# Gated cross-attention block: 11 warm-up products, loads paced by the scores, pick rows without zeros, own semaphores for gates and biases

### Which function is being tuned?

```python
def xattn(q, k, v):            # q = layernorm(x), k = v = ctx, heads of 32 columns
    w = einsum('bhnd,bhmd->bhnm', qh, kh) / sqrt(32)
    w = softmax(w * mask + NEG * (1 - mask))      # |n - m| <= 128
    return einsum('bhnm,bhmd->bhnd', w, vh)       # heads joined again
def ffn(x, w1, b1, w2, b2):
    h = relu(x @ w1.T + b1)                       # 512 -> 2048
    return f16(f8(h) @ f8(w2).T + f16(b2))        # 2048 -> 512
x = x + tanh(g_xattn) * xattn(layernorm(x), ctx, ctx)
x = x + tanh(g_ffn) * ffn(layernorm(x), w1, b1, w2, b2)
```

### What was edited?

Warm-up goes from 24 to 11 products, and three larger ones on `ident16` are put between the first transposes (BETWEEN). The pick rows in memory have 8 rows in place of 32; the other 24 rows of each key tile are zeroed on chip, two tiles by VectorE and two by GpSimd. SyncE issues x and ctx of blocks 0 and 1, ctx of block 2 and two pick tiles ahead of the slots, the rest in slots named in LOADS_AT once that slot's score is done; x of block 1 waits for ctx of block 0 rather than block 1. The first four tiles of w1 are loaded 7 slots ahead of their use. Keys of block 2 are transposed two slots earlier. ScalarE copies the third rows of keys 0 and 1 in slots 1 and 4 and not ahead of slot 0. Gates, b1 and b2 have a semaphore each, waited for where each is first used.

```diff
--- before.py
+++ after.py
@@ -70,15 +70,19 @@
 KT_AT = -24
 K_HI_AT, K_LO_AT = KT_AT - 6, KT_AT - 5
 Q_LATER = {1: 11, 2: 8}
+K_LATER = {2: -2}
+THIRD_AT = {0: 1, 1: 4}
 
 FFN_AT = HEADS * (HALF - 1) + XT_AT + 2
 FFN1_RATE, FFN2_RATE = 8, 4
 
-WARM_UP = 24
+WARM_UP = 11
 FILLED = range(4, 16)
 LAST_SPLIT = 352
+BETWEEN = {(0, 0): 0, (0, 4): 1, (1, 0): 0, (1, 4): 2}
 SPREAD = 9
-W1_AT, W1_STEP = 12, 4
+W1_AT, W1_STEP, W1_AHEAD = 12, 4, 7
+LOADS_AT = (1, 11, 16, 19)
 W2_AT, W2_STEP = FFN_AT - 4, 2
 BULK_AT, BULK_STEP = 16, 8
 
@@ -91,7 +95,7 @@
 
 def key_due(t, at, blocks):
 
-    return [n for n in range(K_DIRECT, blocks) if t == at + HEADS * n]
+    return [n for n in range(K_DIRECT, blocks) if t == at + HEADS * n + K_LATER.get(n, 0)]
 
 
 def query_due(t, at, blocks):
@@ -228,8 +232,10 @@
         m_bank = bank("m_bank")
 
 
-        consts_ready, small_in = sem("consts_ready"), sem("small_in")
+        consts_ready, gates_in = sem("consts_ready"), sem("gates_in")
+        b1_in, b2_in = sem("b1_in"), sem("b2_in")
         ones_ready, nmax_ready = sem("ones_ready"), sem("nmax_ready")
+        picks_cleared = sem("picks_cleared")
         picks_landed = [sem(f"picks_landed{i}") for i in range(BLK)]
         gates_ready, b2_ready = sem("gates_ready"), sem("b2_ready")
         x_landed = [sem(f"x_landed{n}") for n in range(BLOCKS)]
@@ -372,27 +378,26 @@
 
         @block.sync
         def _(sp):
-            sp.dma_start(x1_of(0), x_rows[0]).then_inc(x_landed[0], 16)
-            sp.dma_start(ctx_of(0), ctx_rows[0]).then_inc(ctx_landed[0], 16)
-            for n in range(1, BLK):
+            def load_x(n):
+                sp.dma_start(x1_of(n), x_rows[n]).then_inc(x_landed[n], 16)
+
+            def load_ctx(n):
                 sp.dma_start(ctx_of(n), ctx_rows[n]).then_inc(ctx_landed[n], 16)
-                if n == 1:
-                    sp.wait_ge(ctx_landed[n], 16)
-                sp.dma_start(x1_of(n), x_rows[n]).then_inc(x_landed[n], 16)
-                if n == 1:
-                    for kb in range(2):
-                        sp.dma_start(keys[ROWS:P, kb, :, :], picks).then_inc(picks_landed[kb], 16)
-                elif n == 2:
-                    for kb in range(2, BLK):
-                        sp.dma_start(keys[ROWS:P, kb, :, :], picks).then_inc(picks_landed[kb], 16)
-
-            for i, gate in enumerate((g_xattn, g_ffn)):
-                sp.dma_start(gates[:, i:i + 1], gate.rearrange("(a n) -> a n", a=1).broadcast_to([P, 1])).then_inc(small_in, 16)
-            sp.dma_start(b1_sb[:], b1t).then_inc(small_in, 16)
-            sp.dma_start(norm2[:, 1, :], b2.rearrange("(a n) -> a n", a=1).broadcast_to([P, D])).then_inc(small_in, 16)
+
+            def load_picks(kb):
+                sp.wait_ge(picks_cleared, kb + 1)
+                sp.dma_start(keys[ROWS:ROWS + 2 * GRP, kb, :, :], picks).then_inc(picks_landed[kb], 16)
+
+            load_x(0)
+            load_ctx(0)
+            load_ctx(1)
+            sp.wait_ge(ctx_landed[0], 16)
+            load_x(1)
+            load_ctx(2)
+            load_picks(0)
+            load_picks(1)
 
             for t in CLOCK:
-
                 for n in key_due(t, KT_AT + 2, BLOCKS):
                     if n >= K_DIRECT:
                         sp.wait_ge(k_packed, n - K_DIRECT + 1)
@@ -414,6 +419,22 @@
                                 at = 2 * DH * odd
                                 sp.dma_start(to[rows], packed_q[at:at + rows.stop - rows.start]).then_inc(q_rows[n % QUERIES], 16)
 
+                if t in LOADS_AT:
+                    sp.wait_ge(scores_done, t + 1)
+                if t == LOADS_AT[0]:
+                    load_picks(2)
+                    load_picks(3)
+                    load_x(2)
+                if t == LOADS_AT[1]:
+                    load_ctx(3)
+                if t == LOADS_AT[2]:
+                    load_x(3)
+                if t == LOADS_AT[3]:
+                    for i, gate in enumerate((g_xattn, g_ffn)):
+                        sp.dma_start(gates[:, i:i + 1], gate.rearrange("(a n) -> a n", a=1).broadcast_to([P, 1])).then_inc(gates_in, 16)
+                    sp.dma_start(b1_sb[:], b1t).then_inc(b1_in, 16)
+                    sp.dma_start(norm2[:, 1, :], b2.rearrange("(a n) -> a n", a=1).broadcast_to([P, D])).then_inc(b2_in, 16)
+
                 for n in range(BLK, BLOCKS):
                     if t == BULK_AT + BULK_STEP * (n - BLK):
                         sp.dma_start(ctx_of(n), ctx_rows[n]).then_inc(ctx_landed[n], 16)
@@ -421,8 +442,10 @@
                         sp.dma_start(x1_of(n), x_rows[n]).then_inc(x_landed[n], 16)
 
                 for f in range(FT):
-                    if t == max(0, W1_AT + W1_STEP * (f - W1_STAGES) + 2):
-                        if f >= W1_STAGES:
+                    if t == W1_AT + W1_STEP * f - W1_AHEAD:
+                        if f < W1_STAGES:
+                            sp.wait_ge(scores_done, t + 1)
+                        else:
                             sp.wait_ge(w1_lo_done, 2 * (f - W1_STAGES + 1))
                         sp.dma_start(w1_stage(f), w1t[f]).then_inc(w1_landed[f % W1_STAGES], 16)
 
@@ -460,6 +483,12 @@
                                     pattern=[[-1, 3 * P]], channel_multiplier=1).then_inc(consts_ready, 1)
             nc.gpsimd.memset(ones[:], 1.0).then_inc(ones_ready, 1)
             nc.gpsimd.memset(nmax[:], 0.0).then_inc(nmax_ready, 1)
+
+            pool.wait_ge(nmax_ready, 1)
+            for kb in range(2, BLK):
+                pool.wait_ge(picks_cleared, kb)
+                nc.gpsimd.memset(keys[ROWS:P, kb, :, :].rearrange("p h t -> p (h t)").bitcast(F32), 0.0).then_inc(picks_cleared, 1)
+            pool.wait_ge(picks_cleared, BLK)
 
             def k_lo(n):
 
@@ -553,22 +582,26 @@
             act.wait_ge(q_odd, 1)
             nc.scalar.activation(both(queries[2 * DH:3 * DH, 0], SECOND), both(queries[0:DH, 0], SECOND),
                                  ACT.Copy).then_inc(q_rows[0], 16)
-            for n in range(K_DIRECT):
-                act.wait_ge(k_even, n + 1)
-                act.wait_ge(k_odd, n + 1)
-                nc.scalar.activation(both(keys[2 * DH:3 * DH, n], SECOND), both(keys[DH:2 * DH, n], SECOND),
-                                     ACT.Copy).then_inc(k_rows[n], 16)
 
             for t in CLOCK:
+
+                for n in range(K_DIRECT):
+                    if t == THIRD_AT[n]:
+                        act.wait_ge(k_even, n + 1)
+                        act.wait_ge(k_odd, n + 1)
+                        nc.scalar.activation(both(keys[2 * DH:3 * DH, n], SECOND), both(keys[DH:2 * DH, n], SECOND),
+                                             ACT.Copy).then_inc(k_rows[n], 16)
 
                 for s in range(HALVES):
                     for f in range(FT):
                         if t == ffn1_done_at(s, f) + 1:
                             act.wait_ge(ffn1_done, s * FT + f + 1)
+                            if s == 0 and f == 0:
+                                act.wait_ge(b1_in, 16)
                             nc.scalar.activation(hq[:, f, s % 2, :], f_bank[(f + 1) % 2][:, 0:HALF * P], ACT.Relu,
                                                  bias=b1_sb[:, f:f + 1], saturate=False).then_inc(hq_done, 1)
-                if t == 12:
-                    act.wait_ge(small_in, 64)
+                if t == 27:
+                    act.wait_ge(gates_in, 32)
                     nc.scalar.activation(tg[:], gates[:], ACT.Tanh).then_inc(gates_ready, 1)
 
                 for n, g, u in unit(t, ONES_LAG + 1, BLOCKS):
@@ -655,6 +688,8 @@
                 dve.wait_ge(odd, n + 1)
                 nc.vector.tensor_copy(both(keys[2 * DH:3 * DH, n], pairs), both(keys[DH:2 * DH, n], pairs)).then_inc(done, by)
 
+            for kb in range(2):
+                nc.vector.memset(keys[ROWS:P, kb, :, :].rearrange("p h t -> p (h t)").bitcast(F32), 0.0).then_inc(picks_cleared, 1)
             dve.wait_ge(x_landed[0], 16)
             nc.vector.bn_stats(stats1[:, 0, :], x1_of(0)).then_inc(stats1_done, 1)
             dve.wait_ge(stats1_done, 1)
@@ -695,8 +730,8 @@
                         ).then_inc(q_packed, 1)
                 if t == 0:
                     dve.wait_ge(consts_ready, 8)
-                if t == 14:
-                    dve.wait_ge(small_in, 64)
+                if t == 38:
+                    dve.wait_ge(b2_in, 16)
                     nc.vector.tensor_copy(b2_q[:], norm2[:, 1, :]).then_inc(b2_ready, 1)
 
                 for n in due(t, OUT_COPY_AT):
@@ -996,6 +1031,10 @@
                     transpose_pairs(early_bank("qT", n, pairs), q_split[:, n], pairs).then_inc(q_done, 1)
                 pe.wait_ge(k_lo, n + 1)
                 transpose_pairs(early_bank("kT", n, pairs), k_split[:, n], pairs).then_inc(k_done, 1)
+                for _ in range(BETWEEN[n, pairs.start]):
+
+                    nc.tensor.matmul(s_bank[1][:], ident16[:], ident16[:].unsqueeze(1).broadcast_to([P, 4, P]),
```

(3 more changed lines are left out.)

### What did one profiled run look like?

The page is one execution under the profiler, slowest core; times in us unless marked ns, Lnnn a source line. Parts: engine busy times, 40 slices in busy tenths (PEclk is TensorE's granted clock), DMA queues, the critical chain, the costliest instruction groups (busy, mean ns, idle before and its releaser), DMA issues.

```text
span 239.0 us, 6716 instructions; the slowest of 8 cores (237.0 to 239.0 us)
## 1 busy us (share of the span) xinstructions
PE 222.6 (93%) x2568; PEld 166.3 (70%) x2568; DVE 148.2 (62%) x463; ACT 156.3 (65%) x428; POOL 89.3 (37%) x143
## 2 busy tenths in 40 slices
PE   6949898999859999999999999999999999999995
PEld 6915355555638898787568888875788886588863
DVE  2497788888757459677997795479747403800004
ACT  3494879587796777997678888887778631033310
POOL 6421789479458546574421222224121110000000
PEclk9997999999997999999999999999999999999999
DMA  5694778826835564255013200000110000110002
GB/s 132 158 224 137 168 184 205 224 97 188 171 100 179 143 182 123 73 146 166 0 47 109 71 4 0 3 3 0 47 45 3 4 0 3 44 44 3 0 0 88
DMA packets 12335, 21.01 MB, mean 88 GB/s; under 512 B 2256, under 2 KB 2512, under 8 KB 12304
## 3 DMA queue, kind: packets, MB, share of 16 engines
q1 hardware_dynamic: 12304, 20.60, 31.6%
HBM read 13.38 MB, written 2.10 MB: 65 GB/s over the span
## 4 chain that ended last, share of the span: by engine, by line
PE 78%; DVE 10%; ACT 6%; issue 4%; POOL 0%; DVEq 0%; POOLq 0%
PE f_bank L918 34%; PE f_bank L937 9%; PE o_bank L965 8%; PE t_bank L1021 7%; PE s_bank L1063 6%; PE f_bank L989 3%; PE m_bank L897 3%; DVE masked L771 2%; PE m_bank L873 2%; ACT probs_t L598 2%; PE f_bank L982 1%; ACT xt_hi L621 1%; ACT masked L609 1%; PE s_bank L1048 1%; DVE stats L814 1%
## 5 line engine op out<-in xcount | busy, mean ns | idle before, releaser
L771 DVE CUSTOM_DVE_ANT_0 masked<-s_bank,mask 128x256 f32<-128x256 f32 (+1 forms) x128 | 61.6, 487 | 24.1 <-PE s_bank L1063 21.3
L598 ACT ACTIVATE probs_t<-t_bank 128x256 f32<-128x256 f32 (+1 forms) x128 | 54.7, 434 | 7.6 <-PE t_bank L1021 7.1
L568 ACT ACTIVATE hq<-f_bank,b_sb 128x256 fp8e4<-128x256 f32 x64 | 30.3, 473 | 38.8 <-PE f_bank L918 38.7
L488 POOL TENSOR_SCALAR_AFFINE_SELECT probs_t<-probs_t 128x512 f32<-128x512 f32 x48 | 30.9, 658 | 63.6 <-ACT probs_t L598 63.4
L609 ACT ACTIVATE masked<-masked,nbias 128x256 f32<-128x256 f32 (+1 forms) x80 | 44.2, 553 | 0.6 <-DVE nbias L771 0.6
L1063 PE MATMUL s_bank<-keys,queries 96*128 96x256 f16 (+1 forms) x128 | 39.2, 306 | 5.5 <-DVE nmax L771 2.9
L1021 PE MATMUL t_bank<-queries,keys 128*128 128x128 f16 x320 | 39.7, 222 | 2.7 <-ACT queries L602 1.6
L918 PE MATMUL f_bank<-xt_hi,w_hi 128*128 128x256 f16 x256 | 39.0, 275 | 0.1
L918 PE MATMUL f_bank<-xt_lo,w_hi 128*128 128x256 f16 x256 | 38.9, 275 | 0.0
L918 PE MATMUL f_bank<-xt_hi,w_lo 128*128 128x256 f16 x256 | 38.9, 275 | 0.0
L1021 PEld LDWEIGHTS t_bank<-queries,keys 128*128 128x128 f16 x320 | 23.9, 99 | 18.4 <-ACT probs_t L598 7.1
(11 more groups left out here) (111 smaller groups left out, 288.4 us busy)
## 6 DMA issues: line engine op xcount, KB each, us to landing
w_raw<-in_L_ffn_w SPq DMA_DIRECT2D x16, 256.0 KB, 3.3
y<-in_L_ffn_w SPq DMA_DIRECT2D x16, 256.0 KB, 2.9
x<-in_x SPq DMA_DIRECT2D x8, 256.0 KB, 4.4
ctx_sb<-in_ctx SPq DMA_DIRECT2D x8, 256.0 KB, 4.1
queries<-packed_q SPq DMA_DIRECT2D x14, 128.0 KB, 2.4
out_y<-y SPq DMA_DIRECT2D x7, 256.0 KB, 2.0
keys<-packed_k SPq DMA_DIRECT2D x12, 128.0 KB, 2.6
queries<-packed_q SPq DMA_DIRECT2D x14, 64.0 KB, 2.3
```

The source lines that it names most:

```text
L488: nc.gpsimd.affine_select(out=corner, in_=corner, compare_op=ALU.is_ge, fill=0.0, base=0, pattern=[[0, GRP], [-1 if before else 1, P]], ch ...
L568: nc.scalar.activation(hq[:, f, s % 2, :], f_bank[(f + 1) % 2][:, 0:HALF * P], ACT.Relu, bias=b1_sb[:, f:f + 1], saturate=False).then_inc( ...
L598: nc.scalar.activation(probs_t[:, u % PROBS, h % GRP, 0:width * P], tile[:, 0:width * P], ACT.Exp, scale=SCALE).then_inc(expt_done, 1)
L771: nc.vector.tensor_tensor_reduce(masked[:, m % 3, 0:width * P], tile[:, 0:width * P], mask[:, col:col + width * P], scale, BIG, ALU.add, A ...
```

### How long did it take before?

| | us |
|---|---|
| median of 3 runs | 240.95 (240.23 to 241.0) |
| profiled execution, its own time | 240.75 |
| its span on the slowest core (core 4) | 239.0 |
| PE busy | 222.6 (93%) |
| ACT busy | 156.3 (65%) |
| DVE busy | 148.2 (62%) |
| POOL busy | 89.3 (37%) |

### What was predicted before the run?

It took PE, busy 93% of the span, to set the end once heads run. From 240.95 it took 1.9 for the earlier first score and 0.5 for the first slots: 238.55, rounded to 238.6 us, range 237.2 to 240.5.

### What happened to the run time?

Change in run time: +2.8%.

| | before | after |
|---|---|---|
| median | 240.97 us (240.23 to 241.48, 4 runs) | 247.5 us (246.47 to 248.61, 4 runs) |
| ratio | | 1.0284, 95% interval 1.0236 to 1.0332 |
| profiled execution: time, span | 240.75, 239.0 | 248.39, 246.7 |
| spans of the eight cores | 237.0 to 239.0 | 237.3 to 246.7 |

The kernel became 2.8% slower. The cores, which agreed within 2 us, now differ by 9.

A forecast was written before the change was run, and what follows sets the result against it.

The forecast's parts named there:

- The start: Warm-up to first score: data, not warm-up, release the transposes; first score at about 11.5, 1.9 us earlier.
- the 11 products: Shortened warm-up on PE: eleven products at 0.335 us each take 3.69 us and end at 6.06.
- 2.96: Time in us kept from transposes to first score, mostly DVE copies, taken as 13.38 - 10.42.
- A delay at the start carries through nearly in full: Once heads run, PE, busy 93% of the span, sets the end, so a first-score delay reaches it nearly whole.
- the sum: Whole kernel: 240.95 - 1.9 for the earlier first score - 0.5 for the first slots = 238.55 us.
- loads no longer crowd the packed rows: First slots: given 0.5 us together with ScalarE's key copies between heads and block 2's keys two slots earlier.
- the way to 241.5: Slower side: clock falls sooner and longer after idle, thin PE work, plus load waits; gives back 3 us; slower chance 0.07.
- late x and weights add waits: Slower side: loads tied to scores bring waits; not sized alone, part of the 3 us given back.

### Why was the prediction wrong?

**The main cause.** The new places of the loads. Taken as the distance from the kernel before in the same session, the changed kernel stands at +6.5 us (247.5), and with every load put back and the rest of the change kept at -3.4 (238.06): the places of the loads cost 10 us. Two of them do most of it. The larger is the group of gates, b1 and b2, issued in slot 19 right ahead of the query rows of block 2: with that group alone moved ahead of slot 0 the kernel stood at +0.9 (242.25), 5.6 less. The smaller is w1, whose second piece, due in slot 9, stood in SyncE's queue behind eight issues of packed rows: with w1 alone on its old schedule it stood at +4.5 (245.16), 2.1 less. Moving x and ctx ahead alone gave nothing (+6.8, 248.12), with w1 still late at the same heads. The two parts add to 7.7 of the 10; the other 2.3 show only when the loads are put back together. With x, ctx, the pick tiles, gates, b1 and b2 ahead of slot 0 the kernel stood at +1.0 (241.69), and w1 on its old schedule as well brought it to -3.4: there w1 is worth 4.4 and not 2.1. Put back alone it saves less, because ctx of block 3 is late at the same place (ScalarE waited 0.9 to 1.8 us for it on every core, heads 16 to 20 took 4.5 us where 3.0 is undisturbed), and heads 28 to 32, behind slot 19, took 9.8 us in place of 8.5.

**The start: right in its order, close in size.** The prediction said that data and not warm-up would release the transposes, that two memsets on GpSimd of about 1.1 us each would move the reciprocal root 0.9 us, and that the first score would come at about 11.5, 1.9 us earlier. The memsets took 1.95 us together, the root moved from 5.07 to 5.83, and the first score came at 11.72, 1.66 earlier on the slowest core. The 1.9 us are those of the slowest core, which started late before the change; in the median of the cores the first score came 1.2 us earlier (12.9 and 11.7). One term was mis-sized: the 11 products, 22 instructions, took 5.06 us and not 3.69, as the mean of the 24 products before, 0.335 us, mixes slow and fast ones. Before the change the instructions started 0.21 us apart up to about 7.4 us and 0.11 apart after it, and the clock record of that core begins at 7.49 us, with 1.00. Warm-up ended at 7.43, and the low query parts of the first half were ready only after that, so it did not show in the time. From the first transposes to the first score it took 3.4 us and not 2.96.

**"A delay at the start carries through nearly in full": borne out in a kernel whose loads keep up, and the sum in part by luck.** With the old places of the loads the kernel took 238.06 us, 1.5% (0.8 to 2.2) less than before, inside the predicted 237.2 to 240.5 and 0.5 from the predicted 238.6. Head 127 started 2.5 us earlier there than before (medians 178.4 and 180.9), close to the 2.4 of the sum. But its terms were not those of the prediction: the start gave 1.2 in place of 1.9, and heads 0 to 20 gave another 1.5, of which heads 32 to 44 took 0.3 back, where the prediction had 0.5 for all of this.

**The step that failed: the paced loads, which the sum counted as a gain.** The prediction gave them a place among what brings 0.5 us ("loads no longer crowd the packed rows"), and a share in the way to 241.5 ("late x and weights add waits"). Neither was sized, and they cost 10 us. For w1 the trace before had the numbers: there SyncE issued the eight packed rows of slots 9 and 10 from 21.41 to 26.67 us:

```profile
21.41 2.71 SPq L415 DMA_DIRECT2D queries<-packed_q  x4
24.17 2.50 SPq L405 DMA_DIRECT2D keys<-packed_k  x4
...
28.22 0.32 PE L1063 MATMUL s_bank<-keys,queries 96*128 96x384 f16 x1 [0.68 <-DMA keys<-packed_k]
```

The change puts them all ahead of the second piece of w1. With 3.3 us from issue to landing, the median of the w1 loads, that piece would land at 30.0, where head 16, ahead of which ScalarE splits it, started at 28.2 on that core. For the gates, b1 and b2 it had only a hint: at the start the gates, 0.5 KB each, and b1, 8 KB, took 5.4 to 5.7 us to landing and b2 6.5, nearly as long as the 256 KB loads of x and ctx around them (6.1 to 6.9), with nothing urgent behind them.

**How the loads of slot 19 hold up a core.** The queue gets two broadcasts of one number to 128 partitions, 256 packets of 4 bytes, then b1 and b2. On the slowest core the DMA share over 34 to 36 us was 0.02:

```profile
32.00:34.00 2.00, 2.00 (x23) 1.31 (x19) 0.64 (x3) 0.42 (x2) 1.32 (x3) 0.50 0.16 47
34.00:36.00 2.00, 2.00 (x26) 0.95 (x22) 1.46 (x4) 1.30 (x4) 0.00 (x0) 0.75 0.02 0
```

Everything issued after them landed late: b1, b2, an x and a w1 block after 6.3 to 9.6 us, and then the query rows of block 2 after up to 7.6, where 2.5 is usual. From there the wait went to DVE, which must not overwrite its one buffer of packed queries (3.15 us), to the copy of the values and the minima behind it in DVE's order, and to PE (2.01 us). The Trainium skill, page "DMA: Bandwidth & Descriptors", section "Queues, rings and completion order", says that all DMAs issued by one sequencer share one ring on each of the 16 DMA engines, which consume their descriptors in ring order. The trace agrees: from 33 to 36 us no packet of 2048 bytes started, with b2, an x and a w1 block issued by 34.1. The same page of the Trainium skill, section "Specifications", puts the least size for full rate at 512 bytes; here 4-byte packets ran at 30 to 68 in a microsecond for all engines together, while each took 7 ns by its record, so the engines stood between them and not in them. Four of the eight cores had this still stretch, for 3.2 to 4.1 us.

The gates are the smaller part of it. With only them moved to the front the still stretch was gone but the kernel took 245.91 us (+4.4), 2.1 less than the changed kernel, and heads 28 to 32 took 6.6 us, where all three kinds moved gave 5.1 and +0.9. The larger part, 3.5 us, comes with b1 and b2, another 128 packets of 64 bytes and 256 KB right ahead of the same query rows; which of the two it is no run shows. In the changed kernel itself a core on which 326 packets of 4 bytes started within two microseconds still took 8.2 us for heads 28 to 32.

**What else was a candidate.** The order of the packed rows: with keys of block 2 back in their old slot and the loads still paced the kernel took 247.69 us; the wait moved from heads 16 to 20 to heads 0 to 16. The clock: the prediction's way to the slower side had PE's idle start and thin work lower it. It did fall, to 0.57 over 14 to 18 us on the slowest core, where before the change it was at 0.61 over 18 to 22 us, the same cost at another place; the kernel with all loads put back has the same short warm-up and is faster than before. It fell again to 0.52 after PE had waited two microseconds for ScalarE at 27 to 29 us, so there it followed a wait and did not cause it. After the waits around 45 us it fell once more. On that core the clock record has 0.50 from 28.2 to 35.0 us, in heads 16 to 24, and from 45.3 to 55.5, in heads 28 to 36, so part of what these heads lose is the clock; with the fall at 14.5 that makes 20.5 us at 0.50 in the first 60, where the slowest core before the change had 3.4. No run separates this part from the waits that it followed. The page "TensorE: Matmul & The Clock Gate" of the Trainium skill, section "HAM oscillation — how this bites in real kernels", tells of the same order of events, PE kept waiting for data and its clock falling with that; the 0.52 behind that wait agrees.

**Left open.** Why the gates' packets ran slower in slot 19 (30 to 68 in a microsecond on the slowest core) than ahead of the slots before the change (118 and 195 in two neighbouring ones on that kernel's slowest core, beside full-size packets). On another core of the same execution they ran at 82 and 244. That the eight cores read the same few bytes is true of both. How the 3.5 us divide between b1 and b2. And what the pick tiles of blocks 2 and 3 give by themselves, which went ahead of slot 0 only together with x and ctx.

### What carries over to other kernels?

When loads are moved later, list for the queue, in its order, what stands ahead of each load with a near deadline, and add up issue times (0.33 to 0.6 us for most loads here, and 6.1 us for the eight packed rows together) and landings. Put small loads that nobody waits for where nothing urgent stands behind them: 0.5 KB twice, 8 KB and 256 KB, in the wrong slot, cost 5.6 us, and the two of 0.5 KB alone 2.1 of them. A fix tried alone can hide behind the next late load: w1 gave 2.1 us alone and 4.4 with the others. And judge the parts of a bundled change apart: this one holds 3.4 us of gain under 10 us of loss.

### What did the runs show that was not expected?

- While loads of 4-byte packets ran, the DMA engines of the slowest core started nothing else for 4 us (share 0.02 over two microseconds, 0 GB/s); on half of the cores this lasted 1.3 us or less.
- A shorter lead for w1 that costs nothing measurable in the kernel before (241.36 against 240.69 us, ratio 1.0022, 0.9988 to 1.0057) costs 2.1 us in the changed kernel, where the earlier key block uses the same queue ahead of it, and 4.4 once the other loads are back in place.
- The same program spread its cores over 237.3 to 246.7 us: on the core that kept 237.3 query rows landed after at most 5.8 us and heads 28 to 32 took 5.6 us; on the slowest 7.6 and 10.7. A kernel whose queue has no slack shows it first in the spread of its cores.
- Warm-up products are slow at first: 11 took 0.46 us each and 24 took 0.335 in the mean. In the kernel before 10 and 11 of the instructions started from 4 to 6 and 6 to 8 us and 18 from 8 to 10. The profile's rows show a granted clock of 1.00 for all three stretches, but the clock record of that core begins only at 7.49 us, so the rows say nothing of the time before. The spacing does: it fell from 0.21 to 0.11 us there, as from the lower of TensorE's two levels, 1.2 GHz, to the upper, 2.4 GHz, after 5 us of warm-up products back to back. In the kernel with all loads put back one core's record begins at 6.39 us, and its spacing halves at the same point.
